# Eight transformer stages on one core: the expert routing of two mixture stages is computed inside the attention stages ahead of them, in two groups instead of three

## What was changed

The routing state becomes an object that lives over an attention stage and the experts stage after it. The blocks are cut into two groups, of 24 and 8 (55 and 23 tiles, 78 in all). Narrow attention computes the routing of both groups in the plan's entry ahead of its first step; retention spreads it over steps -4 to 9. The transposes of the token blocks become eight jobs in either plan, copied by ScalarE into a ring of three, and GpSimd scatters from there during the attention. The table of all expert weights is loaded by the end of the attention stage into a buffer that the attention shares with operands which it has finished reading. The experts stage starts with the load of its first tiles. The points at which finished units of four blocks are combined within the tile loop go from five to three.

```diff
-GROUPS = [(0, 6), (6, 26), (26, 32)]
+GROUPS = [(0, 24), (24, 32)]
+XTR = 3
...
-    due = {0: FIRST[1] + 20, 1: FIRST[2] + 6, 2: FIRST[2] + 9, 3: FIRST[2] + 12, 4: FIRST[2] + 15}
+    due = {n: FIRST[1] + 10 + 4 * n for n in range(3)}
```

In `narrow_attention` (plan, ScalarE, GpSimd, SyncE):

```diff
-    plan[-1] += [("proj", 0, 1), ("proj", 0, 0), ("values", 0, 0)]
+    plan[-1] += [("proj", 0, 1), ("proj", 0, 0), ("values", 0, 0), ("logits", 0, 0), ("logits", 1, 0), ("first", 0, 0),
+                 ("first", 1, 0), ("second", 0, 0), ("count", 0, 0), ("second", 1, 0), ("count", 1, 0), ("place", 0, 0),
+                 ("owner", 0, 0), ("place", 1, 0), ("owner", 1, 0)]
...
+    scatter_at = {}
+    for n in range(NCH):
+        u = n // 2 * QUADS + 2 + n % 2
+        plan[u * NS + 1].append(("turnx", n, 0))
+        for x in range(4):
+            scatter_at[u * NS + 4 + x] = 4 * n + x
...
+                    if i in scatter_at:
+                        routed.pool_scatter(scatter_at[i], 0, pool)
+                        routed.pool_scatter(scatter_at[i], 1, pool)
...
+                sp.wait_ge(pv_done, 3 * QUADS * NS)
+                sp.wait_ge(split_step, 16 * (BATCH - 1))
+                sp.dma_start(hall[:, 0:EXPERTS * WALL], wall).then_inc(routed.wall_in, 16)
```

In `retention` (plan and GpSimd):

```diff
+    route_at = {}
+    for g in range(len(GROUPS)):
+        plan[-4].append(("logits", g, 0))
+        plan[4 + g].append(("count", g, 0))
+        for at, stage in ((-3 + g, "exponential"), (g, "first"), (2 + g, "second"), (5 + 3 * g, "place"),
+                          (6 + 3 * g, "owner")):
+            route_at[at] = (stage, g)
+    for n, S in enumerate((4, 6, 8, 14, 16, 18, 22, 24)):
+        plan[S].append(("turnx", n, 0))
...
+                    for n in {1: (0,), 2: (1, 2), 3: (3, 4, 5, 6, 7)}.get(b, ()):
+                        for x in range(4):
+                            routed.pool_scatter(4 * n + x, 0, pool)
+                            routed.pool_scatter(4 * n + x, 1, pool)
```

The steps of the routing hold the instructions that `experts` had, and these are new or changed:

```diff
+    def act_copy(self, n, got, act, released, count):
+        if n >= XTR:
+            act.wait_ge(self.unit_sent[n - XTR], 128)
+        self.nc.scalar.activation(self.xt[:, n % XTR], got.rearrange("p (j n) -> p j n", n=P), ACT.Copy).then_inc(
+            released, 1)
...
+    def pool_scatter(self, i, k, pool):
+        g = [hi for lo, hi in GROUPS].index(next(hi for lo, hi in GROUPS if i < hi))
+        n = i // 4
+        if i in (GROUPS[g][0],) and k == 0:
+            pool.wait_ge(self.slots_ready, g + 1)
+        if i % 4 == 0 and k == 0:
+            pool.wait_ge(self.xt_copied, n + 1)
+        self.nc.gpsimd.indirect_dma_start(
+            out=self.slots_x[g], out_offset=bass.IndirectOffsetOnAxis(ap=self.slots[:, i, k:k + 1], axis=0),
+            in_=self.xt[:, n % XTR, i % 4], in_offset=None).then_inc(self.unit_sent[n], 16)
...
+        self.nc.vector.tensor_copy(self.ranks[:, lo + g:hi + g + 1].rearrange("p n e -> p (n e)"),
+                                   got[:, 0:(nb + 1) * EXPERTS]).then_inc(self.ranked, 1)
```

In `experts` (SyncE and TensorE):

```diff
-                    sp.wait_ge(scattered[g], 32 * (GROUPS[g][1] - GROUPS[g][0]))
+                    for unit in range(GROUPS[g][0] // 4, GROUPS[g][1] // 4):
+                        sp.wait_ge(routed.unit_sent[unit], 128)
...
+                    if biased and b == 1:
+                        sp.dma_start(b2[:], w["b2"].broadcast_to([P, EXPERTS * D])).then_inc(bias_in, 16)
...
-                route_logits(0)
-                pe.wait_ge(table_in, 16 * len(tables_in))
-                turn_x(UNITS[0])
-                route_logits(1)
-                route_logits(2)
-                count_up(0)
-                turn_x(UNITS[1])
-                count_up(1)
-                turn_x(UNITS[2])
-                count_up(2)
-                pe.wait_ge(xt_copied, NCH)
```

More of the change, by code:

```diff
@@ L230, in narrow_attention @@
             plan[u * NS + 5].append(("values", b + 1, 0))
-    BY_ACT = ("proj", "values", "context")
+    scatter_at = {}
[4 more added lines that the diff above has]
+            scatter_at[u * NS + 4 + x] = 4 * n + x
+    BY_ACT = ("proj", "values", "context", "turnx")
+    ON_DVE = ("first", "second", "place", "owner")
     number, read_before = {}, []
@@ L386, in one_job @@
                         turn_context(a)
+                    elif kind in ON_DVE:
+                        pass
+                    elif kind == "logits":
+                        routed.pe_logits(a, ab[:, free_slot(job), 0]).then_inc(ab_full, 1)
+                    elif kind == "count":
+                        routed.pe_count(a, ab[:, free_slot(job), 0], pe).then_inc(ab_full, 1)
+                    elif kind == "turnx":
+                        routed.pe_turn(a, ab[:, free_slot(job), 0]).then_inc(ab_full, 1)
                     else:
@@ L531, in _ @@
                 nc.gpsimd.memset(kx[:], 1.0).then_inc(kx_preset, 1)
-                nc.gpsimd.memset(vq[:], 0.0).then_inc(vq_preset, 1)
-                pool.wait_ge(vq_preset, 1)
-                nc.gpsimd.memset(vq[:, :, :, :, HD:HD + 1], 1.0).then_inc(vq_preset, 1)
+                for half in range(2):
+                    nc.gpsimd.memset(vq[half], 0.0).then_inc(vq_preset, 1)
+                    pool.wait_ge(vq_preset, 2 * half + 1)
+                    nc.gpsimd.memset(vq[half][:, :, :, HD:HD + 1], 1.0).then_inc(vq_preset, 1)
                 def split_maxima(u):
@@ L685, in _ @@
                             add(a)
+                        elif kind in ("logits", "count"):
+                            dve.wait_ge(ab_full, number[kind, a, n] + 1)
+                            got = ab[:, number[kind, a, n] % 2, 0]
+                            if kind == "logits":
+                                routed.dve_tops(a, got, dve)
+                            else:
+                                routed.dve_ranks(a, got, dve)
+                            dve.sem_inc(ab_read["dve"], 1)
+                        elif kind == "first":
+                            routed.dve_first(a, dve)
+                        elif kind == "second":
+                            routed.dve_second(a, dve)
+                        elif kind == "place":
+                            routed.dve_place(a, dve)
+                        elif kind == "owner":
+                            routed.dve_owner(a, dve)
             @block.sync
@@ L1116, in experts @@
+def experts(nc, name, w, res, routed, hall, slots_x, slots_y, biased):
     QB = 4
@@ L1134, in experts @@
         s = Scope(nc, ctx, name)
[L1135 to L1138, removed]
         b2 = s.sb("b2", [P, EXPERTS * D]) if biased else None
[L1141 to L1153, removed]
+        wall, ident = hall[:, 0:EXPERTS * WALL], routed.ident
+        gates, slots, owner = routed.gates, routed.slots, routed.owner
         xin, xT = s.sb("xin", [P, XR, QB, P]), s.sb("xT", [P, 2, QB, P])
@@ L1163, in experts @@
         xT_ps, comb_ps = s.ps("xT_ps", [P, QB, P]), s.ps("comb_ps", [P, QB, P])
[L1164 to L1171, removed]
+        bias_in = s.sem("bias_in")
         loaded = [s.sem(f"loaded{r}") for r in range(XR)]
@@ L1492, in add @@
                                             ALU.add).then_inc(added, 1)
-                dve.wait_ge(table_in, 16 * len(tables_in))
-                for g in range(NG):
-                    route_group(g)
                 if biased:
-                    dve.wait_ge(owner_ready, NG)
+                    dve.wait_ge(routed.owner_ready, NG)
                 copy_xT(0)
@@ L1587, in layout_experts, with retention @@
     t["f2_b2"] = I["L2_ffn_down_b"].reshape(1, EXPERTS * D)
-def retention(nc, name, w, c, xn, res, norm):
+def retention(nc, name, w, c, xn, res, norm, routed, hall, wall):
     STEPS = 8
@@ L1695, in one_job @@
                             mm = nc.tensor.matmul(out[:, j], kt[:, 4 * k + j], v[:, 4 * k + j], start=True, stop=True)
+                    elif kind == "logits":
+                        mm = routed.pe_logits(b, flat)
+                    elif kind == "count":
+                        mm = routed.pe_count(b, flat, pe)
+                    elif kind == "turnx":
+                        mm = routed.pe_turn(b, flat)
                     elif kind == "gate":
@@ L1835, in _ @@
                     for job in plan[S]:
-                        if job[0] == "gate":
+                        if job[0] in ("gate", "turnx"):
                             evacuate(job)
+                    if S in route_at and route_at[S][0] == "exponential":
+                        routed.act_exponential(route_at[S][1], act)
                     if i == 6 and done:
@@ L1902, in evacuate @@
                         dve.wait_ge(stat_step, b * STATS + 3)
+                        dve.sem_inc(ab_read["dve"], 1)
+                    elif kind == "logits":
+                        routed.dve_tops(b, got, dve)
+                        dve.sem_inc(ab_read["dve"], 1)
+                    elif kind == "count":
+                        routed.dve_ranks(b, got, dve)
                         dve.sem_inc(ab_read["dve"], 1)
@@ L1947, in _ @@
```

(26 more changed lines are left out.)

293 lines of the change are left out of this document (170 added, 123 removed).

## The program it belongs to

```python
logits = norm(x) @ gate                       # 4096 tokens x 8 experts
p = softmax(logits); (g1, e1), (g2, e2) = top2(p)
# in the second mixture g1, g2 are divided by g1 + g2 + 1e-9, and every projection has a bias
y_e = (silu(x @ w1[e]) * (x @ w3[e])) @ w2[e] # 128 -> 256 -> 128
out = g1 * y_e1 + g2 * y_e2
```

## Where the time went without the edit

| what | value |
|---|---|
| time, median of 3 (range) | 2959.05 us (2957.01 to 2964.15) |
| profiled execution: its time / its span | 2952.57 us / 2950.7 us |
| mean granted TensorE clock, share of full | 0.885 |
| busy share of the span: TensorE, VectorE, ScalarE, GpSimd | 76%, 64%, 46%, 41% |
| scatters of both experts stages (GpSimd) | 128, 123.3 us busy |
| gathers of both experts stages (GpSimd) | 128, 121.6 us busy |
| first experts stage: from first routing product to last addition ends | 1856.0 to 2105.5 us |
| second experts stage: the same | 2337.9 to 2610.8 us |

### Its profile

One profiled execution on the slowest core, in us unless ns is written; L12 is line 12 of the kernel. 1 busy time (PEld: TensorE's weight loads), 2 busy tenths in 40 slices (PEclk: granted clock), 3 DMA queues, 4 the chain that ended last, 5 costly groups with the idle time before them and its releaser, 6 DMA issues. The chain is left out here.

```text
span 2950.7 us, 51713 instructions
## 1 busy us (share of the span) xinstructions
PE 2251.8 (76%) x18792; PEld 1484.5 (50%) x18792; DVE 1875.4 (64%) x3121; ACT 1353.2 (46%) x3160; POOL 1218.6 (41%) x1107
## 2 busy tenths in 40 slices
PE   5775888878788878567877888678688758767886
PEld 4664555553455553322222222568556558746764
DVE  4997777733777743478686774434366445438993
ACT  1111788843688852246565666345124247411211
POOL 3663666610566620122222211453332072428990
PEclk8998999979899989779999887789799679977997
DMA  1001100000000000302020200242200132200000
GB/s 37 1 1 62 48 2 2 1 9 32 1 2 2 2 8 0 81 12 66 23 66 23 66 23 2 94 117 68 88 2 2 53 104 86 58 26 1 1 1 30
DMA packets 92996, 95.99 MB, mean 33 GB/s; under 512 B 14380, under 2 KB 74574, under 8 KB 91726
## 3 DMA queue, kind: packets, MB, share of 16 engines
q1 hardware_dynamic: 62094, 64.81, 7.4%
q0 software_dynamic: 8192, 16.79, 2.0%
q10 hardware_dynamic: 22464, 11.14, 1.3%
HBM read 52.54 MB, written 39.78 MB: 31 GB/s over the span
## 5 line engine op out<-in xcount | busy, mean ns | idle before, releaser
L509 ACT ACTIVATE a_pr<-a_st 128x512 f32<-128x512 f32 (+1 forms) x512 | 267.1, 576 | 223.7 <-PE a_st L401 222.1
L632 DVE TENSOR_REDUCE a_tops<-a_ab 128x8 f32<-128x1024 f32 (+1 forms) x240 | 262.3, 1146 | 123.9 <-PE a_ab L308 120.3
L824 PE MATMUL a_ct_ps<-a_ident,a_pv 128*128 128x128 f32 x2048 | 256.3, 286 | 86.1 <-DVE a_pv L950 86.1
L824 PEld LDWEIGHTS a_ct_ps<-a_ident,a_pv 128*128 128x128 f32 x2048 | 244.5, 199 | 116.0 <-DVE a_pv L950 113.7
L2223 ACT ACTIVATE f0w_ex<-f0w_sv_ps,f0w_shift,f0w_rnorm 128x128 f32<-128x128 f32 x512 | 228.8, 468 | 71.7 <-DVE f0w_shift L2373 71.7
L308 PE MATMUL a_ab<-a_kx,a_qx 48*128 48x128 bf16 (+3 forms) x1152 | 158.0, 307 | 117.7 <-DVE a_tops L632 47.0
L1316 ACT ACTIVATE f_wc<-f_wall 128x772 f32 x170 | 143.6, 847 | 153.4 <-PE f_y_ps L1262 150.6
L401 PE MATMUL a_st<-a_qx,a_kx 51*128 51x512 bf16 (+3 forms) x768 | 200.7, 361 | 3.2 <-ACT a_pr L509 1.8
L417 PE MATMUL a_ob<-a_pr,a_vq 128*32 128x512 f32 (+3 forms) x1536 | 191.3, 573 | 10.6 <-ACT a_osum L483 10.0
L2298 POOL TENSOR_TENSOR f0w_rnorm<-f0w_clipped,f0w_minus_half 128x16 f32<-128x16 f32 x64 | 188.2, 2941 | 22.6 <-DVE f0w_clipped L2333 22.3
L1371 POOL DMA_INDIRECT f_yg<-slots_y,f_slots x128 | 121.6, 950 | 182.1 <-DMA slots_y<-f_y 133.5
(11 more groups left out here) (328 smaller groups left out, 5347.0 us busy)
## 6 DMA issues: line engine op xcount, KB each, us to landing
a_stacked<-a_part SPq DMA_DIRECT2D x48, 256.0 KB, 3.8
f_xin<-slots_x SPq DMA_DIRECT2D x38, 256.0 KB, 3.4
slots_y<-f_y ACTq DMA_DIRECT2D x38, 256.0 KB, 2.6
f_wall<-in_f_wall SPq DMA_DIRECT2D x2, 3088.0 KB, 10.7
a_kx<-a_stacked SPq DMA_DIRECT2D x32, 192.0 KB, 3.5
a_qx<-a_stacked SPq DMA_DIRECT2D x32, 192.0 KB, 4.6
slots_x<-f0w_zeros SPq DMA_DIRECT2D x1, 3008.0 KB, 16.1
slots_x<-f0w_zeros SPq DMA_DIRECT2D x2, 1216.0 KB, 11.9
```

The source lines that it names most:

```text
L509: nc.scalar.activation(pr[:, i % PRS, e, at:CH], st[:, n % STB, 0:CH - at], ACT.Exp, scale=SCALE8).then_inc(exp_done, 1)
L632: nc.vector.tensor_reduce(out, ab[:, sl, :, 0:cols].rearrange("p j (a n) -> p j a n", n=P), AX.X, ALU.max).then_inc(ab_read["dve"], 1)
L824: mm = nc.tensor.matmul(ct_ps[:, 0:P], pv[:, i % 2, g].rearrange("p h d -> p (h d)"), ident[:], start=g == 0, stop=g == HEADS - 1)
```

## A guess before measuring

Each experts stage was taken as bound by serial routing, then its tile loop, then GpSimd's gathers. The sum was 2959 - 118 (experts) + 48 (attention) = 2889 us, range 2850 to 2927.

## Timing with the edit

Run time went down by 1.7%.

| kernel | median | range, runs | ratio to before, 95% |
|---|---|---|---|
| before | 2958.03 us | 2956.97 to 2964.15, 4 | 1 |
| after | 2912.18 us | 2906.51 to 2914.65, 4 | 0.9832 (0.9809 to 0.9855) |

The change takes 46 us off. The profiled execution of after took 2910.12 us, its span is 2908.4 us, its mean granted clock 0.889.

A forecast was written before the change was run, and what follows sets the result against it.

The forecast's parts named there:

- The gain: Both experts stages: work removed ahead of and inside the tile loops, -59 us a stage, -118 us for both.
- the price: Both attention stages: added work of 8 us and 10 us in narrow attention and 30 us in retention, +48 us.
- routing ahead of the tiles: Each experts stage, before its first tile: 42 us pass with no tile begun, 9 us left for first load, transpose, copy; -33 us.
- stall of an input load for scatters: Each experts stage, inside the tile loop: TensorE stands 21.4 us for a load waiting for the middle group's scatters; -21 us.
- 11 fewer tiles before the long row of gathers: Each experts stage: 55 tiles instead of 66 stored before the first long row of gathers, 1.86 us a tile; -20 us.
- 12 gathers more behind that point: Each experts stage, from the long row on: GpSimd has 64 gathers left instead of 52, 1.25 us each; +15 us.
- overhang of the routing chain: Narrow attention, before VectorE's first maximum: 16.9 us of VectorE idle time hides most of the routing; 8 us added.
- eight transposes and copies on the busy loop: Narrow attention's loop: the token blocks' transposes and their copies add 10 us.
- The forecast of +30 us: Retention: VectorE busy 29.0 and TensorE 35.1 of 40 us, so logits, routing and transposes find little room; +30 us.
- The way to be slower: Attention: scatters on GpSimd delay masks and decay products; all 128 exposed return 160 us, about 3000 us; slower: 0.04.
- The transfer of the weights into the shared buffer: Attention: the weights' transfer moves under attention and should cost nothing.

## Review

### Why the direction was right and the cost of the added work was not

The kernel is 46 us faster, 2912 us after 2958, because the two experts stages lose 127 us (250.4 to 187.4 and 273.8 to 210.0) and the two attention stages in which the routing and the scatters now lie grow by only 90 us (643.6 to 689.3 and 231.5 to 275.9); the remaining few us lie in stages that nothing touched. The forecast was 2889 us, 70 us faster, with a range of 2850 to 2927. The gain was sized nearly right (118 us forecast), the price at about half (48 us). The time lies in the range in part by luck: some 5 to 9 us that the forecast didn't name fell away in untouched stages, and the gain was 9 us larger, against a price 42 us too low.

**The gain.** Forecast -118 us, measured -127. Point by point, in the first experts stage:

| term of the sum | forecast | measured |
|---|---|---|
| routing ahead of the tiles | 33 us off | 37 off (from attention's last addition to the first up-projection 43.1 to 5.9 us) |
| stall of an input load for scatters | 21 off | 21 off (21.4 to none) |
| 11 fewer tiles before the long row of gathers | 20 off | 19 off (tiles of 1.70 us, not 1.86) |
| 12 gathers more behind that point | 15 on | 15 on (52 in 65 us, 64 in 80 us) |

The forecast took 1.86 us for a tile by counting all 85 tiles up to a gather at 2077.82 us. That gather stood in a row that was already running, so its start doesn't tell when a tile was done. The row of gathers that waits for 66 tiles began earlier, in the kernel before:

```profile
2032.59 0.95 POOL L1371 DMA_INDIRECT f_yg<-slots_y,f_slots  x1 [57.10 <-DMA slots_y<-f_y]
```

Up to there a tile took (2032.59 - 1898.25 - 21.4) / 66, or 1.71 us, as in the kernel after. A kernel with the routing ahead but in three groups of 8, 16 and 8 blocks had a first experts stage of 187.1 us, no longer than with two, and a second one 10 us longer: the last two terms are worth 0 and 10 us together, 5 on the mean, as forecast, and the rest of the gain is the routing and the scatters done ahead.

**Narrow attention: the step that failed.** The forecast was 8 us of overhang of the routing chain (a guess, with no sum behind it) and 10 us for eight transposes and copies on the busy loop. The overhang came out at 10 us, from a lead of 55 us to 65. The loop behind it, however, got 26 and 36 us longer in two pairs of profiles. I had priced the transposes and copies by the time that they take, and what counted was where they stand. At the second step of a unit ScalarE waits for the transposed blocks and copies them ahead of the sums that TensorE waits for, so that the sums are copied 1.8 us later. At the worst such place TensorE is idle for 1.23 us instead of 0.74 and does its next eight products in 1.93 us instead of 1.06, at a granted clock of 0.51 against 1.00, and VectorE stands 4.24 us instead of 1.22 ahead of its next maximum. Over the seven units in which a maximum follows, VectorE stood 3.0 to 4.2 us instead of 1.22, 18.6 us together: by the one place where TensorE's clock stayed at its upper level (1.8 us more), 12.4 us are the delay in ScalarE's stream, and the other 6 us came where the clock was lower. With the transposes and their copies placed one step later and nothing else changed, VectorE stood 1.22 us at all seven, the stage was 19 us shorter, and the kernel took 2895 us.

What remains of the loop's cost, 10 to 17 us, isn't settled. With routing ahead but no transposes, copies or scatters the loop took 610.1 us at a granted clock of 0.81, without the routing 596.4 us at 0.87, with the same 3647 products in it. With the transposes placed later it had more work and took 605.5 us at 0.87. The loop of the kernel before took 588.6 us at 0.88 and 595.1 at 0.89. What sets it over 600 us once the routing stands ahead no run here shows.

**Retention: the other half of that step.** The forecast of +30 us, an estimate for which VectorE's and TensorE's busy shares were named but no sum was given, was right that the new work finds little room, and too low: it was 44 us. Without the routing's computation the stage was 27.4 us shorter: 7.6 us ahead of the first step, where the products of the logits take TensorE 12.0 us, and 20.4 us in the steps. Some 9 us of the steps' growth are no work but standing: five small operations of VectorE lasted 2.0 to 2.5 us instead of 0.2 to 0.3, while GpSimd did its products. With the same operations at other steps they took 0.2 to 0.3 us and the stage was 8.8 us shorter. Transposes, copies and scatters account for a further 12 us; the remaining 5 us no run separates. Busy shares of the kernel before couldn't show the standing time, as it arises only once both engines meet, and the profile after counts it as busy time of VectorE.

**The way to be slower.** It was that 128 scatters of 1.25 us hold GpSimd up, for about 3000 us (which leaves the other 48 us of added work out of the sum). With the scatters left out the kernel took 2912.4 us against 2912.2, narrow attention didn't get shorter (693.0 us) and retention took 4 us less: GpSimd had the room. The transfer of the weights into the shared buffer cost narrow attention nothing, as forecast: with that buffer and that transfer but none of the other new work, the stage took 651.0 us, against 649.7 in a further run of the kernel before. For retention no run tests it.

### What to carry to other kernels

Work that is moved from a stage that waits into a stage that is busy gives back what the waits say, and that side of the sum can be read from a few rows; the other side is priced by the place of each moved instruction in its engine's stream and by what stands behind it there, not by its own duration (transposes and a copy of 0.6 to 0.7 us each cost 1.8 to 3.0 us at each of seven places, and moving them by one step took all of that back). When small operations of VectorE are laid beside elementwise products on GpSimd, look in the trace for operations that end together with those products. After such a change read each stage's length, since an effect of 9 us can be lost in a total whose unchanged stages differ by as much between executions.

### What the runs showed of the hardware

**VectorE beside GpSimd.** Operations of VectorE with two operands in SBUF, of 64 elements a partition, took 2.09, 2.40 and 2.02 us beside a product of GpSimd of 2.35 us, and ended within 0.1 us of its end; reductions of 64 elements, with one operand, took 0.22 us beside the same products; and in a row of scatters issued by GpSimd the same operations with two operands took 0.23 us between two scatters and 0.29 and 0.22 us beside one. The Trainium skill, page "SBUF — State Buffer", section "Who interferes with whom", says that an instruction of VectorE with two SBUF inputs contends with one of GpSimd that reads SBUF, that the later one waits until the earlier is done, and that a `tensor_reduce` doesn't contend. The trace agrees on all three points.

**TensorE's clock.** At seven places of narrow attention's loop in the kernel after, TensorE stood 1.23 us and then did the same eight products. At six of them the granted clock of the 2.1 us behind the stand was 0.50 to 0.73, so it was for part or nearly all of that time at the level of 1.2 GHz, and the products took 1.23 to 1.93 us. At the seventh it was 1.00, the level of 2.4 GHz, and they took 1.07 us. With the transposes moved TensorE stood 0.74 us at these places, the clock was 1.00 at all seven, and the products took 1.06 us. A delay of 1.8 us in ScalarE's stream so cost VectorE 1.8 us of standing where the clock stayed and up to 3.0 us where it fell. Why it stayed at that one place, after the same stand, no run here shows.

**Gathers and scatters.** At the median each takes 0.94 to 0.96 us of GpSimd, and 0.30 us of issue lie between one and the next, 1.25 to 1.27 us in all, in every kernel of this study. Single ones took longer: gathers up to 1.20 us, scatters up to 1.22 us in narrow attention and up to 1.86 us in retention. In the kernel whose gathers of one mixture all read one row they were issued at the same pace, but their data landed 12.8 us after the issue at the median, against 2.5 us with the rows spread.
